# Adding the bias row of attention scores inside TensorE's accumulation instead of in VectorE's reduction

## The edit

The row product now has the row's high and low parts as columns of a stationary operand of 4 columns (`back_pull`: high, low, high, low), multiplied once with the tokens' high part and once with their low part: 4 matmuls in the place of 6, giving 4 partitions. ScalarE copies these 4 x 512 with a sign (`sides` column 0: 1, 1, -1, -1) into fp32r, and VectorE corrects the copy with a new instruction (`vector_back_row`), so that partitions 0 and 1 stay the rounded sums and partitions 2 and 3 hold what the rounding lost. Each score gets a seventh matmul, with 4 rows of ones as the stationary operand and these 4 rows as the moving one, which adds the bias in PSUM. VectorE then takes a plain maximum. The fp32 tile of the row and the pair `pull_wide` go.

```diff
-                m.row = sb(n + "row", [P, TOK], F32, st)
-                m.pull_wide = pair(n + "pull_wide", [P, KD, P], st)
+                m.row = sb(n + "row", [4, TOK + P], F32R, st)
+        back_pull = sb("back_pull", [P, KD, 4], F32R)[:, :, :]
...
@@ -804,10 +804,12 @@
             q.e.tensor_reduce(back_cols[:, :], gen.of("back_cols")[:, 0:4 * KD].rearrange("p (n h) -> p n h", h=2), AX.X,
                               ALU.add).then_inc(*los.mark("back_cols"))
             q.wait_ge(*los.last())
-            pull = back_cols[:, KD:2 * KD].unsqueeze(2).to_broadcast([P, KD, P])
-            q.e.tensor_copy(att[0].pull_wide[0], pull).then_inc(*los.mark())
+            pull = back_cols[:, KD:2 * KD]
+            q.e.tensor_copy(back_pull[:, :, 0], pull).then_inc(*los.mark())
+            q.e.tensor_copy(back_pull[:, :, 2], pull).then_inc(*los.mark())
             q.wait_ge(*los.last())
-            q.e.tensor_tensor(att[0].pull_wide[1], pull, f32(att[0].pull_wide[0]), ALU.subtract).then_inc(*los.mark("back_pull"))
+            q.e.tensor_tensor(back_pull[:, :, 1], pull, f32(back_pull[:, :, 0]), ALU.subtract).then_inc(*los.mark())
+            q.e.tensor_tensor(back_pull[:, :, 3], pull, f32(back_pull[:, :, 0]), ALU.subtract).then_inc(*los.mark("back_pull"))
             hi, lo = back_keys_folded()
             dve_low(q, ("fold", "back"), lo, gen.of(("fold", "back")), hi)
 
@@ -1064,21 +1066,32 @@
             vector_project(q, ("kb", 0, b), a0.s3, of_back_query)
 
 
+        row4, ones4 = a0.row[:, 0:TOK], a0.row[:, TOK:TOK + P]
+
         def tensor_back_row(q, b):
             use, x = ("row", 0, b), a0.xl[0]
-            bank, emptied = gen.take(use, his, use)
+            bank, emptied = gen.take(use, los, use)
             q.wait_ge(*emptied)
             q.wait_ge(*los.of("back_pull"))
             for k in range(KD):
-                mm = three(q, bank, (a0.pull_wide[0][:, k, :], a0.pull_wide[1][:, k, :]), (x[0][:, k, :], x[1][:, k, :]), k == 0,
-                           k == KD - 1)
+                for h, part in enumerate(x):
+                    mm = q.e.matmul(bank[0:4, :], back_pull[:, k, :], part[:, k, :], start=k + h == 0, stop=k + h == KD,
+                                    skip_group_check=True)
             mm.then_inc(*projected.mark(use))
 
         def scalar_back_row(q, b):
             use = ("row", 0, b)
             q.wait_ge(*projected.of(*use))
-            q.wait_ge(*back.of("nbias", b - 1, 1, TT - 1))
-            act_high(q, use, a0.row[:, :], gen.of(use))
+            q.wait_ge(*back_scored.of(b - 1, 1, TT - 1))
+            q.e.activation(row4, gen.of(use)[0:4, :], ACT.Copy, scale=col("sides", 0)[0:4, :]).then_inc(*his.mark(use))
+
+        def vector_back_row(q, b):
+            use = ("row", 0, b)
+            if b == 0:
+                q.e.tensor_scalar(ones4, ident[0:4, :], 0.0, 1.0, ALU.mult, ALU.add).then_inc(*los.mark("ones4"))
+            q.wait_ge(*his.of(*use))
+            q.e.scalar_tensor_tensor(row4, gen.of(use)[0:4, :], col("sides", 1)[0:4, :], f32(row4), ALU.mult, ALU.add).then_inc(
+                *los.mark(use))
 
         def tensor_back_values(q, b):
             x = a0.xl[0]
@@ -1105,6 +1118,7 @@
             c = slice(i * P, (i + 1) * P)
             q.wait_ge(*ready(("pick", b, which)))
             q.wait_ge(*los.of("kb", 0, b, KD - 1))
+            q.wait_ge(*los.of("row", 0, b))
             if which:
                 q.wait_ge(*back_exped.of(b, 0, i))
             else:
@@ -1112,18 +1126,15 @@
                 if i == CHUNKS - 1:
                     q.wait_ge(*los.of("pt", 0, b, TT - 1, 3))
             for k in range(KD):
-                mm = three(q, ps[:, i, :], (a0.s4[0][:, k, c], a0.s4[1][:, k, c]), (a0.s3[0][:, k, :], a0.s3[1][:, k, :]),
-                           k == 0, k == KD - 1)
-            mm.then_inc(*back_scored.mark((b, which, i)))
-
-        LOWEST = -3.4028234e38
+                three(q, ps[:, i, :], (a0.s4[0][:, k, c], a0.s4[1][:, k, c]), (a0.s3[0][:, k, :], a0.s3[1][:, k, :]),
+                      k == 0, False)
+            q.e.matmul(ps[:, i, :], ones4, row4, start=False, stop=True, skip_group_check=True).then_inc(
+                *back_scored.mark((b, which, i)))
 
         def vector_back_scores(q, b, which, i):
             q.wait_ge(*back_scored.of(b, which, i))
             q.wait_ge(*back.last())
-            q.wait_ge(*his.of("row", 0, b))
-            q.e.tensor_tensor_reduce(ps[:, i, :], ps[:, i, :], a0.row[:, :], 1.0, LOWEST, ALU.add, ALU.max,
-                                     top2[:, which, i:i + 1]).then_inc(*back.mark())
+            q.e.tensor_reduce(top2[:, which, i:i + 1], ps[:, i, :], AX.X, ALU.max).then_inc(*back.mark())
             q.wait_ge(*back.last())
             q.e.tensor_scalar(nbias2[:, which, i:i + 1], top2[:, which, i:i + 1], -SCALE, None, ALU.mult).then_inc(
                 *back.mark(("nbias", b, which, i)))
@@ -1884,6 +1895,7 @@
                         if b:
                             vector_turn_out(q, b - 1)
                             vector_back_keys(q, b)
+                            vector_back_row(q, b)
                             vector_measure(q, "out", 0, b - 1)
                             convert(q, "d", context(0, b)[6:8])
                         else:
```

More of the change, by code:

```diff
@@ L131 @@
     matmul = transpose = activation = tensor_copy = tensor_tensor = tensor_scalar = scalar_tensor_tensor = op
-    tensor_reduce = tensor_tensor_reduce = reciprocal = bn_stats = bn_aggr = memset = nop = then_inc = wait_ge = dma_start = op
+    tensor_reduce = reciprocal = bn_stats = bn_aggr = memset = nop = then_inc = wait_ge = dma_start = op
     indirect_dma_start = reg_mov = reg_add = op
```

## The computation

```python
Q_sub = _linear(subword_emb, Wq_s, bq_s)
K_char = _linear(char_emb, Wk_c, bk_c)
V_char = _linear(char_emb, Wv_c, bv_c)
scores2 = jnp.einsum('bqh,bkh->bqk', Q_sub, K_char) * scale
sub2char = jnp.einsum('bqk,bkh->bqh', jax.nn.softmax(scores2, axis=-1), V_char)
...
sub2char = _interp_linear(sub2char, L_char)   # 1601 rows to 512, from two picked rows each
```

## Where the time went without the edit

| | |
|---|---|
| median of 3 runs | 1436.33 us (1435.92 to 1439.72) |
| the profiled execution | 1439.72 us, span 1437.9 us |
| mean granted TensorE clock | 0.981 of full speed |
| TensorE (PE) busy | 1353.1 us, 94% |
| TensorE weight loads (PEld) busy | 1261.8 us, 88% |
| VectorE (DVE) busy | 768.5 us, 53% |
| ScalarE (ACT) busy | 734.6 us, 51% |
| GpSimd (POOL) busy | 478.3 us, 33% |

### Profiler output for the unedited kernel

How to read it: one execution, slowest core, us unless ns; L and a number is a source line. 1 busy time by engine, 2 the same in 40 slices (tenths; PEclk the granted TensorE clock), 3 DMA queues, 4 the chain that set the end, 5 groups by cost and what they waited for, 6 DMA issues and landing times. The chain is left out here.

```text
span 1437.9 us, 25705 instructions
## 1 busy us (share of the span) xinstructions
PE 1353.1 (94%) x9972; PEld 1261.8 (88%) x9972; DVE 768.5 (53%) x1692; ACT 734.6 (51%) x1403; POOL 478.3 (33%) x378
## 2 busy tenths in 40 slices
PE   6989989989898999999999999999999989999997
PEld 5977968858856999999999998899999879988996
DVE  5555575666666353453454323556766765355322
ACT  4363554454354555555555554464544636555554
POOL 0100001001013465565665444111201256766443
PEclk9999999999998999999999999999999989999999
DMA  6112031220114463563553333211312265665232
GB/s 234 42 38 63 15 109 45 68 69 32 60 45 139 99 150 50 148 157 49 143 153 60 52 51 59 88 56 68 124 34 89 75 198 153 133 152 115 38 55 39
DMA packets 73677, 127.52 MB, mean 89 GB/s; under 512 B 7952, under 2 KB 53664, under 8 KB 73504
## 3 DMA queue, kind: packets, MB, share of 16 engines
q1 hardware_dynamic: 46816, 81.92, 17.6%
q0 software_dynamic: 26688, 43.34, 16.2%
HBM read 100.44 MB, written 24.79 MB: 87 GB/s over the span
## 5 line engine op out<-in xcount | busy, mean ns | idle before, releaser
L2513 DVE TENSOR_TENSOR m_hidden_lo<-m_act_out,m_hidden_hi 128x512 fp32r<-128x512 f32 x224 | 154.8, 692 | 362.2 <-ACT m_hidden_hi L2453 304.2
L428 PE MATMUL banks<-m_down_hi,m_hidden_hi 128*128 128x256 f32 x896 | 260.6, 291 | 4.5 <-DVE m_hidden_lo L2513 4.0
L428 PE MATMUL banks<-m_down_lo,m_hidden_hi 128*128 128x256 f32 x896 | 256.0, 286 | 0.4 <-issue 0.4
L428 PE MATMUL banks<-m_down_hi,m_hidden_lo 128*128 128x256 f32 x896 | 255.7, 285 | 0.0
L428 PE MATMUL banks<-m_xt_hi,m_up_hi 128*128 128x256 f32 x640 | 184.9, 289 | 3.9 <-issue 3.8
L428 PE MATMUL banks<-m_xt_hi,m_up_lo 128*128 128x256 f32 x640 | 181.5, 284 | 0.2 <-issue 0.2
L428 PE MATMUL banks<-m_xt_lo,m_up_hi 128*128 128x256 f32 x640 | 181.4, 283 | 0.3 <-issue 0.3
L428 PEld LDWEIGHTS banks<-m_down_hi,m_hidden_hi 128*128 128x128 f32 x896 | 172.8, 193 | 10.0 <-DVE m_hidden_lo L2513 4.8
L428 PEld LDWEIGHTS banks<-m_down_lo,m_hidden_hi 128*128 128x128 f32 x896 | 172.9, 193 | 0.6 <-issue 0.6
L428 PEld LDWEIGHTS banks<-m_down_hi,m_hidden_lo 128*128 128x128 f32 x896 | 172.6, 193 | 0.1
L2587 POOL DMA_INDIRECT m_other_block<-rows,list_i x84 | 94.2, 1122 | 160.3 <-DVE list_i L1517 93.3
(11 more groups left out here) (393 smaller groups left out, 3478.0 us busy)
## 6 DMA issues: line engine op xcount, KB each, us to landing
stage<-in_up SPq DMA_DIRECT2D x22, 512.0 KB
stage<-in_down SPq DMA_DIRECT2D x21, 512.0 KB
stage<-in_ctx_rows SPq DMA_DIRECT2D x20, 512.0 KB
stage<-in_ctx_cols SPq DMA_DIRECT2D x24, 402.0 KB
m_stage<-in_down SPq DMA_DIRECT2D x10, 512.0 KB
m_stage<-in_up SPq DMA_DIRECT2D x9, 512.0 KB
rows<-xn SPq DMA_DIRECT2D x8, 528.0 KB, 3.6
stage<-in_ctx_picked SPq DMA_DIRECT2D x8, 512.0 KB
```

The lines of the kernel that those rows point to most:

```text
L428: mm = q.e.matmul(dst, a, b, start=first and n == 0, stop=last and n == 2, skip_group_check=True)
L2513: q.e.tensor_tensor(lo, m.act[(n * HP + h) % ACTS], f32(hi), ALU.subtract).then_inc(*hidden_lo.mark((layer, n, h)))
```

## Forecast, written ahead of the run

TensorE was taken as almost without gaps in the first attention, except two waits for VectorE in each batch. The terms summed to about +0.7 us, with +0.5 us for the row's longer way: 1437.5 us forecast, range 1433.5 to 1441.5 us.

## On the chip

New time over old: 1.0081, so slower.

The kernel after took 1446.95 us (median of 6 runs, 1443.44 to 1452.65) against 1437.7 us before (6 runs, 1435.92 to 1439.92): a ratio of 1.0081 with a 95% interval of [1.0051, 1.0109], so slower by 0.8%. All 27 recorded executions of the kernel after have a median of 1448.46 us (1441.85 to 1459.17), and a later comparison of the same two kernels on one chip gave 1.0090 [1.0056, 1.0124]. The forecast was 1437.5 us, within 0.3%.

A forecast was written before the change was run, and what follows sets the result against it.

The forecast's parts named there:

- The added matmuls start 0.23 us apart, +5.5 us of TensorE work: First attention, TensorE: 32 matmuls added in the scores, 8 removed in the row products, 24 more at 0.23 us: +5.5 us.
- The second scores' matmuls fit into the wait for the finishing pass: First attention: 16 matmuls (+3.7 us) absorbed by about 1.5 us a batch of TensorE waiting; VectorE gains about 0.1 us a batch.
- The first scores' matmuls are paid, less 0.4 us: 16 matmuls ahead of the values projection's wait: +3.7 us, less some 0.4 us a batch from VectorE, about +2.1 us.
- The shorter row product gives back 1.8 us: First attention, TensorE: 2 fewer 512-column matmuls in each row product return 8 x 0.23 = 1.8 us.
- the row's longer way costs 0.5 us: The bias row's longer path through ScalarE and VectorE in the first attention adds 0.5 us.
- The maximum takes 0.6 to 0.69 us, so VectorE saves 0.17 us on each score: VectorE, 32 scores: plain maximum replaces add with maximum and read (0.70 + 0.14 us), -5.4 us; four row corrections cost +2.8 us.
- The other side: Slower: VectorE's saving goes unused and all 24 matmuls lengthen the stage, 1436.3 + 5.5 = 1441.8 us; chance of slower 0.20.

## Looking back

### Why the prediction was wrong

The main cause of the slower kernel: the matmul that was added to each of the 32 scores has 4 rows and stands between matmuls of 128 rows, and each such change there and back stops TensorE for 0.40 us. The added matmul costs 0.63 us and not 0.23, 32 times. With ones and zeros filled up to 128 rows, and next to nothing else changed, it costs 0.23 us, and the kernel took 1441.4 us where the changed one took 1448.5 us on the same chip (1435.1 us before): 7.1 of the 13.4 us. The last of the four batches shows it at full clock. From one finishing pass of VectorE (the last step ahead of TensorE's transposes) to the next lay 100.4 us in both traces with the 4-row matmul, 98.1 us in both with 128 rows, 97.7 us in the kernel before and 97.5 us with the added matmul left out. The kernel without it took 1426.5 us, beside 1436.9 us for the kernel before.

A batch makes eight scores, four for each of the two picked rows; they are called its first and its second scores.

- **The added matmuls start 0.23 us apart, +5.5 us of TensorE work: this step failed.** The pitch was read from matmuls among their like. The right sum is 32 x 0.63 - 8 x 0.23 = 18.3 us. The trace before had the price in another stage: 0.40 us at two 16-row matmuls, nothing at 65 rows. The Trainium skill has a rule that fits, in TensorEngine Tiling (Array Packing), Key Properties: "Changing tiling mode (not just tile) drains the TensorE". The same page of the Trainium skill lists, under Available Configurations, modes of 128, 64 and 32 rows, and the trace agrees, with its 0.40 us at 4 and 16 rows and none at 65. That a matmul of 4 rows selects such a mode is argued and not shown. Also by the Trainium skill, in TensorE: Matmul & The Clock Gate, Why this matters for your kernels, a single matmul of 32 rows takes as long as one of 128: the trace agrees within a group of 4-row matmuls (0.23 us apart), and not for one that stands alone (0.63 us).
- **The second scores' matmuls fit into the wait for the finishing pass: this failed with it.** 4 x 0.63 = 2.5 us a batch don't fit into 1.5 us, and the wait fell from 6.0 to 0.3 us in all. It also was the wrong account. VectorE paces the four scores from the second one on, since a conversion of 0.99 us and the reciprocals stand between the second and the third; so what counts is when the second score is there, 2.0 us and not 1.4 us behind the first. When the four 4-row matmuls were put together ahead of the first score, TensorE had less work and the second score came no sooner, and the kernel stayed slow (1450.6 us).
- **The first scores' matmuls are paid, less 0.4 us: right in kind, wrong in size.** Up to the third first score a batch became 1.98 us longer, about 3 x 0.63 us and the 0.31 us of the next point, less 0.2 us that are not accounted for.
- **The shorter row product gives back 1.8 us, and the row's longer way costs 0.5 us: this failed too.** Its four matmuls are 0.23 us apart as assumed (137.07 to 137.76 us). But in batches 1 to 3 the transposes behind them then wait for PSUM banks that VectorE empties later, the row's own bank among them. From the row product to the next forward scores were 3.04 or 3.05 us in place of 2.73 or 2.74 us, in every trace of a changed kernel. Only in batch 0 did 0.47 us come back (6.87 in place of 7.34 us). So this stretch became 3 x 0.31 - 0.47 = 0.5 us longer in all, where the two terms together forecast 1.3 us less.
- **The maximum takes 0.6 to 0.69 us, so VectorE saves 0.17 us on each score: right in the duration (0.69 us), wrong in the saving.** The old instruction's read of 0.14 us overlapped the 0.70 us, and a score gains only 0.07 us. The last part of a batch shows it: 0.24 us for three scores when TensorE is in time, and 0.11 us in the changed kernel. The forecast 5.4 us are some 2.4 us, an estimate from 32 x 0.07 to 32 x 0.08 us.
- **The other side was named with 5.5 us, 1441.8 us, and a chance of 0.20.** It was bounded by the same pitch, so the range ended below the measured 1446.95 us.

In the traces the loss is 11.6 us at the last finishing pass of the first attention (417.5 against 405.9 us) and 10.8 us at the last store of the second; the medians differ by 9 to 13 us. Some 1.4 us of the 11.6, an estimate, are TensorE's clock and not the change: two stretches of 36 us of the first attention had a granted clock of 0.95 and 0.91 after, and of 0.95 and 0.95 before.

What stays open: the 128-row version is 4 to 6 us above the kernel before where its part in the first attention would give some 3 to 4 us; in both its traces the way from the last finishing pass to the last store of the second attention was 736 us, and 732 us before. The kernel without the added matmul was faster than before by 10 us in the medians, with an interval from 0.7 to 10.8 us. Its traced execution was 11.1 us shorter, nearly all of it in the last expert stage (289.2 against 299.6 us, at a granted clock of 0.97 against 0.95) and none of it in the first attention, where the clock was lower than before (0.91, 0.91 and 0.95 in three stretches of 36 us). So nothing in the trace credits the change with the 10 us, and their cause stays open. A version that hides the group of four in TensorE's wait took 1446.2 us; its first attention had a lower clock than that of the version to compare with, and it shows neither a gain nor none.

### What to carry to other kernels

Before a matmul of few rows is added among matmuls of 128, look for one in the trace and take the distance of its neighbours, not its own duration: here the change cost 0.40 us, nearly twice the matmul's 0.23 us. Filling up to 128 rows with zeros avoids the change where the tile has room; putting several small ones together pays the change once, but only helps if no consumer waits for what then stands behind them. Work moved from an engine with slack to the one that is 94% busy has to be priced at the steps which its consumer waits for, not by the sum. A saved duration counts only as far as the next start comes sooner, and a shorter product gives nothing back when what stands behind it then waits for its banks.

### What the hardware showed unexpectedly

- A change from 128 rows to 4 or 16 and back costs TensorE 0.39 to 0.40 us in all, at 512 and at 256 columns, for one matmul, two or four; 65 rows cost nothing, nor does a stationary operand of 4 columns.
- The weight load on either side of the change isn't done under the matmul before it: it starts with its own matmul (310.60 and 311.03 us), where others start a matmul ahead.
- VectorE's add with maximum (0.70 us) and its read (0.14 us) overlap: the next instruction starts 0.80 us after the first, against 0.73 us for the plain maximum of 0.69 us.
- The last expert stage took between 288 and 300 us in the traces of these kernels, though none of them changes it: two profiled executions with equal spans can hide 11 us.
